# Scaling the upper instead of the lower tanh half first in the attention logits of a four-layer graph kernel

### What is the reference?

```python
node_proj = h @ Wf + bf                      # [1536, 256]
img_proj_n = (img_feats @ Wi + bi)[batch_ids]  # 36 regions, 256 wide
logits = (jnp.tanh(node_proj[:, None, :] + img_proj_n) @ Wa)[..., 0] + ba[0]
att = jax.nn.softmax(logits, axis=1)
img = jnp.einsum('nr,nrd->nd', att, img_n)
h1 = h @ Wn + bn
neigh = jax.ops.segment_sum(h1[src], dst, num_segments=N)
msg = neigh + img @ Wim + bim
out = jax.nn.relu(jnp.concatenate([msg, h1], axis=1) @ Wap + bap)
```

### What was edited?

The upper half is scaled by its column first, in one instruction for every lot, and the combining pass then scales the lower half and adds. ScalarE takes tanh of the upper half ahead of the lower one. The waits go with their instructions: the upper tanh waits for the combining pass of the lot before (one buffer), the lower one for TensorE's use of the lot two before.

```diff
@@ VectorE, halves()
                     n_halves[0] += 1
+                    dve.wait_ge(upper_ready, n + 1)
+                    dve.tensor_scalar(upper, upper, wa[:, 0:1], None, ALU.mult).then_inc(upper_scaled, 1)
+                    dve.wait_ge(upper_scaled, n + 1)
                     dve.wait_ge(lower_ready, n + 1)
-                    for v in lower[n % 2]:
-                        x = dve.tensor_scalar(v, v, wa[:, 1:2], None, ALU.mult)
-                    x.then_inc(lower_scaled, 1)
-                    dve.wait_ge(lower_scaled, n + 1)
-                    dve.wait_ge(upper_ready, n + 1)
                     g = 0
                     for v in lower[n % 2]:
                         groups = v.shape[1]
-                        x = dve.scalar_tensor_tensor(v, upper[:, g:g + groups, :], wa[:, 0:1], v, ALU.mult, ALU.add)
+                        x = dve.scalar_tensor_tensor(v, v, wa[:, 1:2], upper[:, g:g + groups, :], ALU.mult, ALU.add)
                         g += groups
                     x.then_inc(halves_ready, 1)
@@ ScalarE
             for n in range(LOTS):
                 c, a = divmod(n, 9)
+                if n:
+                    act.wait_ge(halves_ready, n)
+                for g in range(4):
+                    x = act.activation(upper[:, g, :], proj[:, 0, 512 * c:512 * c + 512], ACT.Tanh, bias=pbias[:, 0, 9 * g + a:9 * g + a + 1])
+                x.then_inc(upper_ready, 1)
                 if n >= 2:
                     act.wait_ge(halves_used, n - 1)
                 for g in range(4):
                     x = act.activation(lower_of(n, g), proj[:, 1, 512 * c:512 * c + 512], ACT.Tanh, bias=pbias[:, 1, 9 * g + a:9 * g + a + 1])
                 x.then_inc(lower_ready, 1)
-                if n:
-                    act.wait_ge(halves_ready, n)
-                for g in range(4):
-                    x = act.activation(upper[:, g, :], proj[:, 0, 512 * c:512 * c + 512], ACT.Tanh, bias=pbias[:, 0, 9 * g + a:9 * g + a + 1])
-                x.then_inc(upper_ready, 1)
```

More of the change, by code:

```diff
@@ L232, in program @@
         ip_cp, ipt_ps, g_ps, g_cp = sem("ip_cp"), sem("ipt_ps"), sem("g_ps"), sem("g_cp")
-        upper_ready, lower_ready, lower_scaled, halves_ready, halves_used = [sem(x) for x in (
-            "upper_ready", "lower_ready", "lower_scaled", "halves_ready", "halves_used")]
+        upper_ready, lower_ready, upper_scaled, halves_ready, halves_used = [sem(x) for x in (
+            "upper_ready", "lower_ready", "upper_scaled", "halves_ready", "halves_used")]
         lt_ready, ln_ps, logit_ready, exp_ready, att_ready, att_ps, att_cp = [sem(x) for x in (
```

### What did one profiled run look like?

The page is one execution under the profiler, slowest core; times in us unless marked ns, Lnnn a source line. Parts: engine busy times, 40 slices in busy tenths (PEclk is TensorE's granted clock), DMA queues, the critical chain, the costliest instruction groups (busy, mean ns, idle before and its releaser), DMA issues.

```text
span 1935.0 us, 22757 instructions
## 1 busy us (share of the span) xinstructions
PE 1824.1 (94%) x7442; PEld 875.2 (45%) x7454; DVE 862.0 (45%) x1969; ACT 586.5 (30%) x1179; POOL 8.0 (0%) x29
## 2 busy tenths in 40 slices
PE   5897887898999899999999999999999999999998
PEld 3555455443434344444444444454444445444443
DVE  7887786386664722010122232424343342584123
ACT  2555555336662421111111010232232323232100
POOL 1000000000000000000000000000000000000000
PEclk9999999999999599999999999999999999999999
DMA  7999988811000521000001111700000010021011
GB/s 180 260 254 245 232 223 215 317 72 39 0 1 6 185 103 38 6 0 1 22 0 55 33 39 58 322 1 1 27 1 28 1 38 1 1 71 60 22 55 44
DMA packets 46807, 157.50 MB, mean 81 GB/s; under 512 B 8746, under 2 KB 10690, under 8 KB 38246
## 3 DMA queue, kind: packets, MB, share of 16 engines
q1 hardware_dynamic: 42160, 142.27, 24.7%
q10 hardware_dynamic: 4534, 13.78, 1.9%
HBM read 120.38 MB, written 35.65 MB: 81 GB/s over the span
## 4 chain that ended last, share of the span: by engine, by line
PE 77%; DMA 8%; DVE 7%; issue 3%; DVEq 2%; ACT 1%; another core or an unknown queue 1%; POOL 0%; ACTq 0%; POOLq 0%; SPq 0%
PE psum L1311 31%; PE psum L1297 28%; PE psum L1542 6%; DMA hs<-in_L_gnn_basis 6%; PE psum L1443 2%; PE psum L1493 2%; PE psum L1207 1%; PE psum L1228 1%; PE psum L1379 1%; PE psum L1461 1%; DMA adj<-in_L_gnn_basis 1%; PE psum L1227 1%; DMA wb<-in_L_gnn_Wn 1%; DMA hs<-in_x 1%; DVE hs L612 1%
## 5 line engine op out<-in xcount | busy, mean ns | idle before, releaser
L1311 PE MATMUL psum<-hs,adj 128*128 128x512 f16 x2880 | 638.0, 379 | 1.7 <-DVE hs L766 1.7
L1297 PE MATMUL psum<-wb,xt 128*128 128x512 f32 x1152 | 507.4, 598 | 3.7 <-DVE hs L905 3.4
L1311 PEld LDWEIGHTS psum<-hs,adj 128*128 128x128 f16 x2880 | 280.8, 98 | 343.5 <-issue 20.9
L1297 PEld LDWEIGHTS psum<-wb,xt 128*128 128x128 f32 x1152 | 217.8, 192 | 264.8 <-issue 264.7
L1093 ACT ACTIVATE ua<-ua 128x512 f32<-128x512 f32 x60 | 37.8, 629 | 332.3 <-DVE ua L914 184.6
L846 DVE TENSOR_TENSOR vt<-psum,adj 128x512 f32<-128x512 f32 x24 | 16.6, 692 | 271.9 <-PE psum L1297 271.9
L910 DVE SCALAR_TENSOR_TENSOR vt<-psum,scl,xt 128x512 f32<-128x512 f32 x60 | 44.9, 748 | 199.7 <-PE psum L1311 199.7
L1542 PE MATMUL psum<-hs,adj 128*128 128x512 f32 x288 | 123.8, 592 | 0.0
L1081 ACT ACTIVATE lnst<-lnst,bcol 128x1 f32<-128x1 f32 x24 | 7.1, 295 | 282.1 <-DVE lnst L826 282.1
L840 DVE SCALAR_TENSOR_TENSOR hs<-psum,gates,hs 128x512 f16<-128x512 f32 x48 | 33.8, 747 | 121.0 <-ACT hs L1112 121.0
L1297 PE MATMUL psum<-adj,xt 128*128 128x512 f32 x192 | 86.3, 592 | 0.0
(11 more groups left out here) (242 smaller groups left out, 1920.3 us busy)
## 6 DMA issues: line engine op xcount, KB each, us to landing
hs<-in_L_gnn_basis SPq DMA_DIRECT2D x38, 960.0 KB, 13.5
adj<-in_L_gnn_basis SPq DMA_DIRECT2D x26, 960.0 KB, 16.3
aw_scratch<-xt ACTq DMA_DIRECT2D x12, 768.0 KB, 9.2
adj<-aw_scratch SPq DMA_DIRECT2D x1, 9216.0 KB, 36.4
x_scratch<-adj SPq DMA_DIRECT2D x24, 256.0 KB, 2.1
hs<-x_scratch SPq DMA_DIRECT2D x24, 256.0 KB, 2.6
ts_scratch<-adj SPq DMA_DIRECT2D x1, 4608.0 KB, 23.6
as_scratch<-adj SPq DMA_DIRECT2D x1, 4608.0 KB, 16.6
```

The lines of the kernel that those rows point to most:

```text
L1297: x = pe.matmul(psum[:, bank, :], xt[:, i, k, :], w[:, k, :], start=first and k == 0, stop=last and k == 3)
L1311: x = pe.matmul(psum[:, i % 2 + (4 * half if own else 0), :], adj[:, m, j, P * i:P * i + P], hs[:, t, half, j, :], start=n == 1 or (own an ...
```

### What were the times without the change?

| what | value |
|---|---|
| time, median of 3 | 1938.74 us (1936.8 to 1942.33) |
| the profiled execution: time, span | 1936.8 us, 1935.0 us |
| mean granted TensorE clock | 0.982 |
| busy over the span: PE, DVE, ACT | 94%, 45%, 30% |
| 382 to 448 us (`h1`, 6 lots): busy PE, DVE, ACT | 62.34, 54.77, 31.07 of 66 us |
| 448 to 464 us (first aggregation tile): busy PE, DVE, ACT | 12.96, 8.87, 10.30 of 16 us |
| 464 to 597 us (aggregation): busy PE, DVE, ACT | 133.00, 83.10, 90.62 of 133 us |
| 612 to 700 us (softmax, normalisation): busy PE, granted clock | 78.44 of 88 us, 0.73 |
| scaling pass L734 of an even lot, 128x2048 | 1.28 us |
| tanh L1056, 128x512, median | 707 ns |

### What was expected?

Bound: TensorE before (14.74 us per tile), the `upper` loop after (15.1). Lot 7 +2.4, lots 8 and 9 at +2.8, eight tiles 3.4: +6.2; first stretch -0.3; total +5.9. Forecast 1944.8 us, 8 in 10 between 1941.0 and 1949.0.

### Did it help?

Run time went up by 0.51%.

| | before | after |
|---|---|---|
| time, median of 6 runs each | 1938.38 us | 1949.25 us (1946.62 to 1950.4) |
| ratio, 95% interval | | 1.0051 (1.0038 to 1.0064) |
| the profiled execution: time, span | 1936.8, 1935.0 us | 1938.78, 1937.0 us |
| first aggregation matmul to first subtraction of the softmax, profiled | 448.82 to 626.60: 177.78 us | 446.80 to 632.61: 185.81 us |

The kernel is slower by 0.4 to 0.6%. The profiled execution of the changed kernel is faster than every timed run of it, so the two spans (1935.0 and 1937.0) show 2 us of it only. The stretch that the change touches, the aggregation, shows more: it grew by 8.03 us.

The account below looks back on a forecast made before the run.

Parts of the forecast that it names:

- The loop: Aggregation, release to release of `upper`: both tanh batches, hand-over and combining pass take 7.5 and 7.6 us, 15.1 per tile.
- term for a tile: Aggregation, the eight tiles to lot 25: each was to add 0.42 us.
- The start: Lot 7 in the aggregation: ends at 466.25 instead of 463.79, so its product moves by 2.4 us.
- The scaling pass: VectorE's scaling in the aggregation: its 1.28 us was to hide under the lower tanh.
- the stretch ahead of it: First stretch: three odd lots scale in one instruction instead of two, about -0.3 us.
- The eight tiles from lot 9 to lot 25: Aggregation after lot 9: eight more tiles at 0.42 us each add 3.4 us.
- The term that was too small: Aggregation, lots 8 and 9: they end at 481.4, their product at +2.8 us, after 2.4 at lot 7.
- The rest moves along: Everything behind 612 us: claimed to move along with the delay, with no term of its own.

### Why was the prediction right, and what it left out?

The main cause, stated outright: the one buffer for the upper tanh half. Before the change the lower tanh (2.5 us) ran beside the combining pass, and a lot was ready sooner than TensorE needed it. After it both tanh batches and the combining pass stand one behind the other, 15.13 us for two lots against the 14.74 us that TensorE needs for a tile. The aggregation stretch (first aggregation matmul to the first subtraction of the softmax), TensorE-bound before, grew from 177.8 to 184.7 and 185.8 us in two traces of the changed kernel. Of the 8.0 us in the one, 2.5 came before TensorE's matmuls on lot 7 (its product), 2.7 between the products of lots 7 and 9, and 2.8 from there to lot 25; of the 6.9 us in the other, 2.4, 1.5 and 2.9.

- **The loop.** The prediction priced it from four durations of the old trace at 15.1 us for two lots; it measured 15.13. Its term for a tile, 0.42 us, does not follow from its own 15.1 and 14.74 us, which leave 0.37; measured was 0.39. With the new order kept for lots 8 to 26 alone, so that only this loop acted, the stretch grew by 3.53 us (forecast for those tiles: 3.2 to 3.8), with the clock at 1.00 throughout. With ScalarE's new order but VectorE still scaling the lower half, the scaling pass stands in the loop too; the same sum gave 17.8 us a tile and a stretch of 209 us, and it took 208.79 us (the kernel 1.77% slower), with the products of lots 11 and 13 17.76 us apart.
- **The start.** It said that lot 7, the first that TensorE is already waiting for, would come 2.4 us later; it came 2.45 and 2.44 us later in the two traces.
- **The scaling pass** (1.28 us) hides under the lower tanh, as it said: it ends at 460.5, the tanh at 461.6. The Trainium skill, "VectorE: DVE Perf Modes", section "The perf-mode tier table", lists `tensor_scalar` on fp32 in SBUF at 2x and `tensor_tensor` at 1x, 1227 and 2293 ns for 2048 elements. The trace agrees with 1.28 us for the scaling pass, and its two-operand combining pass goes at the slower pace, 2.35 us. The change did not move work between the two, so this changes nothing in the sum.
- **What the sum left out: the clock.** The prediction added 2.4, 0.4 and 3.4 to 6.2 us in the aggregation and took off 0.3 for the stretch ahead of it; measured were 6.9 and 8.0 us, and ahead about 0.2 less (from the first to the last of the twelve `h1` tiles it is 48.7 instead of 48.9 us). The eight tiles from lot 9 to lot 25, forecast at 3.4 us, gave 2.8 and 2.9: seven grew by 0.39 each, the first by 0.15 only, as TensorE itself was late at lot 9 and did not wait for it. The term that was too small is the one between lots 7 and 9. The prediction let TensorE go on at its old pace behind the wait and put 0.4 us there; measured were 1.5 and 2.7: TensorE, idle for 3.86 us in front of lot 7, was granted 1.2 GHz instead of 2.4 for a time behind it. Eight f32 matmuls of 512 columns then took 5.00 us in the trace that lost 2.7, and 3.83 in the one that lost 1.5, instead of 3.60. With the new order up to lot 7 and the old one behind, the wait and the fall came without the tight loop: the stretch grew by 3.87 us, 2.44 of them the late lot and 1.43 what came behind. The Trainium skill, "TensorE: Matmul & The Clock Gate", section "What's actually happening", says that the gate follows how busy TensorE has been, passes these two levels, and that its phase varies from run to run. The traces agree: behind the same wait of 3.86 us the clock cost 2.7 us in one execution of the changed kernel and 1.5 in another. A wait of this length should have been a term of the sum.
- **The rest moves along.** The prediction said so for all behind 612 us, and the traces do not bear it out to the microsecond. From the first subtraction of the softmax to the first aggregation matmul of the next layer it is 140.8 us before, and 138.0 and 138.8 in the two traces after. The difference lies in matmuls that ran at half clock in one trace and not in another: the twelve transposes behind the subtraction took 2.83 us before, 1.54 and 1.67 after. Whether the change gives this back is open. Of the traces of all kernels measured here, it is, in the five in which lot 7 came late, 137.9 to 139.3 us, and in the two in which it did not, 140.8 and 141.0; but these are single executions, and where the clock falls differs between two executions of one kernel.

Over both stretches, up to the first aggregation matmul of the next layer, the changed kernel took 323.8 and 323.5 us against 318.6. That is 5.2 and 4.9 us more, near the 6.2 us forecast. The cause of the loss was foreseen, but this nearness is in part luck: between lots 7 and 9 the delay grew by 2.3 and 1.1 us more than forecast, and the part behind the aggregation came out 2.8 and 2.0 us shorter.

The forecast was 1944.8 us (its terms, 1938.74 and 5.9, give 1944.6), between 1941.0 and 1949.0. The first timing gave 1949.25, a quarter of a microsecond above that range, at a ratio whose lower end (1.0038) is above the 1.0031 that was forecast; a second timing gave 1944.88 us at 1.0028 (1.0012 to 1.0044). The two intervals in us are 7.4 to 12.4 and 2.3 to 8.5. The second holds all the traces' figures, 6.9 and 8.0 us for the aggregation alone and 4.9 and 5.2 us over both stretches; the first holds only the 8.0. What the first timing has beyond them (its median lies 10.9 us above) stays open: no trace exists of one of those executions. Their mean granted clock was 0.978 to 0.981, against 0.983 in the traced one, so TensorE spent more time at half clock in them, but where is not known. With VectorE's half of the change alone the aggregation grew by 2.9 us and both stretches together by 0.9, and the time did not grow measurably (0.9979 to 1.001, that is -4.1 to +1.9 us).

### What carries over to other kernels?

Changing the order of two producers around a single buffer changes which of them waits for its release. Add up the loop from release to release, out of durations in the old trace, and compare it with the pace of the engine that sets the end: here 15.1 against 14.7 us was enough to take the chain away from TensorE. Then ask where TensorE will stand idle for the longest time, and add a term for matmuls behind that wait at half clock: here it was 1.4 to 2.7 us. Where the loop is the slower one by more than that, the term costs nothing: with ScalarE's half of the change alone TensorE came 1.6 to 1.7 us late out of a half-clock stretch and then waited 1.3 to 1.4 us instead of 2.95, and the tile still took 17.8 us.

### What did the runs show of the hardware?

- A wait of 3.86 us of TensorE was followed by matmuls at half clock in three of three traces, one of 5.25 us and one of 2.67 us in the one trace that had each. One of 1.4 us in front of lot 7 was not, in either of two (the kernel before, and the new order from lot 8 on). The waits of 0.32 us in every tile of the changed kernel lowered nothing.
- Short waits are no safe side: at the end of the `h1` stretch TensorE waits 0.88 to 1.62 us and then, 2.6 us behind, 1.54 us. What followed ran at half clock in three traces and at full clock in four, and the changed kernel did it both ways (four transposes in 1.09 us in one of its traces, in 0.63 us in the other).
- With ScalarE's half alone TensorE waited 2.95 us in five tiles of the aggregation. Matmuls at half clock followed three of these waits and not the other two, and none of the four waits of 1.26 to 1.38 us:

```profile
506.52 0.63 PE L1379 MATMUL psum<-hs,one_pad 128*32 128x512 f32 x3 [2.95 <-DVE adj L741]
...
508.01 3.60 PE L1297 MATMUL psum<-wb,xt 128*128 128x512 f32 x8
...
524.28 0.63 PE L1379 MATMUL psum<-hs,one_pad 128*32 128x512 f32 x3 [2.95 <-DVE adj L741]
...
525.94 5.12 PE L1297 MATMUL psum<-wb,xt 128*128 128x512 f32 x8
...
542.03 0.63 PE L1379 MATMUL psum<-hs,one_pad 128*32 128x512 f32 x3 [1.26 <-DVE adj L741]
```

- The same program starts its aggregation anywhere from 446.8 to 451.1 us (the two traces of the changed kernel), and 35 runs of one kernel spread over 15 us. A difference of 0.3% is found in a stretch of a trace sooner than in the time.
